# Token blocks taken one by one between the mixture of experts and attention

## The edit

It has these parts:

- SP reads back only the first outputs (`y0`); ACT issues the reads of the second ones (`y1`) from its own queue, in both layers.
- In both layers ACT scales `y0` by the first weight, and DVE adds `y1` times the second weight into it. In layer 1 DVE then adds the sum to z in a step of its own (`residual1`); before, it added both products to z directly.
- DVE and PE take the steps (combine, transpose, residual, hidden state, statistics, normalising, projection) in an order that interleaves the blocks.
- The fill of `kp` is split in two: all but the scatter buffers is filled before the scatters have landed, the rest after.
- GpSimd fills its value buffers right after the scatters, ahead of the powers, and adds the output bias `bo` to z after the first values rather than before them.
- The transposes of the first normalisation use banks 4 and 5, before 6 and 7.

```diff
+        YT_AT = sum(int(np.prod(shape)) for shape, dt in tile_bufs[:-1])
@@ SP, combine_loads
                 for j in range(NBLK):
-                    for k in range(2):
-                        at = DUMP + N * k + BLK * j
-                        sp.dma_start(y_pairs[m][:, k, TB * j:TB * (j + 1), :], ...).then_inc(y_ld[j], 16)
+                    at = DUMP + BLK * j
+                    sp.dma_start(y_pairs[m][:, 0, TB * j:TB * (j + 1), :], ...).then_inc(y_ld[j], 16)
@@ GpSimd, attention
-                power(norm1[l].var, norm1[l].rstd, l)
-                pool.wait_ge(moe[l].comb, NBLK * (l + 1))
+                if l == 1:
+                    for k in range(YT):
+                        pool.wait_ge(sct[k], 2 * SCT[k])
                 pool.memset(v, 0.0).then_inc(s.vinit, 1)
...
-                for j in range(NBLK):
-                    pool.wait_ge(norm1[l].hn, NBLK * l + j + 1)
-                    zb = z[:, TPB + TB * j:TPB + TB * (j + 1), :]
-                    pool.tensor_tensor(zb, zb, mid(row(f"bo{l}"), TB), ALU.add).then_inc(s.zb, 1)
+                power(norm1[l].var, norm1[l].rstd, l)
...
                 values(0, 0)
                 values(1, 1)
+                for j in range(NBLK):
+                    zb = z[:, TPB + TB * j:TPB + TB * (j + 1), :]
+                    pool.tensor_tensor(zb, zb, mid(row(f"bo{l}"), TB), ALU.add).then_inc(s.zb, 1)
@@ ACT, end of token_moe
-                if m == 0:
-                    ...
+                for k in range(YT):
+                    act.wait_ge(sct[k], (m + 1) * SCT[k])
+                for j in range(NBLK):
+                    at = DUMP + N + BLK * j
+                    act.dma_start(y_pairs[m][:, 1, TB * j:TB * (j + 1), :], ...).then_inc(y_ld[j], 16)
+                act.wait_ge(prep[m].we, m + 1)
+                y0 = y_pairs[m][:, 0]
+                for t in range(NT):
+                    if t % TB == 0:
+                        act.wait_ge(y_ld[t // TB], (m + 1) * Y_LD)
+                    act.activation(y0[:, t, :], y0[:, t, :], ACT.Copy, scale=pair[:, 2, t:t + 1]
+                                   ).then_inc(x.w2k, 1)
@@ DVE, after the first mixture
-                    dve.memset(kp[:].bitcast(F32), TWO_ONES).then_inc(g.pad, 1)
+            dve.memset(keys[:, 0:YT_AT], TWO_ONES).then_inc(g.pad, 1)
+            for k in range(YT):
+                dve.wait_ge(sct[k], SCT[k])
+            dve.memset(keys[:, YT_AT:], TWO_ONES).then_inc(g.pad, 1)
@@ DVE
+            def combine(m, j):
+                y0, y1 = y_pairs[m][:, 0], y_pairs[m][:, 1]
+                for t in range(TB * j, TB * (j + 1)):
+                    dve.wait_ge(moe[m].w2k, NT * m + t + 1)
+                    ins = dve.scalar_tensor_tensor(out=y0[:, t, :], in0=y1[:, t, :], scalar=pair[:, 3, t:t + 1],
+                                                   in1=y0[:, t, :], op0=ALU.mult, op1=ALU.add)
+                ins.then_inc(moe[m].comb, 1)
+            def residual1(j):
+                dve.wait_ge(moe[1].comb, NBLK + j + 1)
+                zj = z[:, TPB + TB * j:TPB + TB * (j + 1), :]
+                dve.tensor_tensor(zj, zj, y_pairs[1][:, 0, TB * j:TB * (j + 1), :], ALU.add).then_inc(g.z_ok, 1)
@@ DVE, attention
-                statistics(n1, 0)
-                statistics(n1, 1)
-                normal(n1, 0)
-                statistics(n1, 2)
-                normal(n1, 1)
-                project(0)
-                statistics(n1, 3)
-                rest(0, 0)
+                def known(j):
+                    dve.wait_ge(g.z_ok, NBLK * l + j + 1)
+                    statistics(n1, j)
+
+                combine(l, 0)
+                if l == 0:
+                    combine(0, 1); residual0(0); combine(0, 2); residual0(1); hidden(0); known(0)
+                    combine(0, 3); hidden(1); normal(n1, 0); residual0(2); known(1); hidden(2)
+                    residual0(3); normal(n1, 1); project(0); known(2); rest(0, 0); hidden(3); rest2(0, 0)
+                else:
+                    residual1(0); known(0); combine(1, 1); residual1(1); normal(n1, 0); known(1)
+                    combine(1, 2); normal(n1, 1); residual1(2); project(0); combine(1, 3)
+                    rest(0, 0); known(2); rest2(0, 0); residual1(3)
                 normal(n1, 2)
-                rest2(0, 0)
+                known(3)
                 normal(n1, 3)
                 value(0)
@@ PE, after the first mixture
-            (all 16 transposes of y0, then all 16 products with weff)
+            turn_y(0)
+            turn_y(1)
+            pe.wait_ge(g.mix, B * E)
+            hidden(0)
+            turn_y(2)
+            hidden(1)
+            turn_y(3)
@@ PE, attention
-                transpose(norm1[l], 0, 6)
-                transpose(norm1[l], 1, 6)
+                transpose(norm1[l], 0, 4)
+                if l == 0:
+                    hidden(2)
                 pe.wait_ge(norm1[l].hT, NBLK * l + 1)
                 project(0)
-                transpose(norm1[l], 2, 6)
-                transpose(norm1[l], 3, 6)
+                if l == 0:
+                    hidden(3)
+                transpose(norm1[l], 1, 4)
+                transpose(norm1[l], 2, 4)
+                transpose(norm1[l], 3, 4)
                 value(0)
```

More of the change, by code:

```diff
@@ L341, in combine_loads @@
                 for j in range(NBLK):
-                    for k in range(2):
-                        at = DUMP + N * k + BLK * j
-                        sp.dma_start(y_pairs[m][:, k, TB * j:TB * (j + 1), :],
-                                     y_dram[m][at:at + BLK, :].rearrange("(t p) d -> p t d", p=P)
-                                     ).then_inc(y_ld[j], 16)
+                    at = DUMP + BLK * j
+                    sp.dma_start(y_pairs[m][:, 0, TB * j:TB * (j + 1), :],
+                                 y_dram[m][at:at + BLK, :].rearrange("(t p) d -> p t d", p=P)).then_inc(y_ld[j], 16)
             def attention(l):
@@ L355, in queries_keys @@
                     else:
-                        sp.wait_ge(g.pad, 3)
+                        sp.wait_ge(g.pad, 4)
                     sp.dma_start(qp[MROW:MROW + MROWS, r, :], qp[2 * 32:2 * 32 + MROWS, r, :]).then_inc(s.qk_ld, 16)
@@ L632, in token_moe @@
                         nonlinear(n + 1)
-                if m == 0:
[L634 to L640, removed]
+                for k in range(YT):
+                    act.wait_ge(sct[k], (m + 1) * SCT[k])
+                for j in range(NBLK):
+                    at = DUMP + N + BLK * j
+                    act.dma_start(y_pairs[m][:, 1, TB * j:TB * (j + 1), :],
+                                  y_dram[m][at:at + BLK, :].rearrange("(t p) d -> p t d", p=P)).then_inc(y_ld[j], 16)
+                act.wait_ge(prep[m].we, m + 1)
[5 more added lines that the diff above has]
+                                   ).then_inc(x.w2k, 1)
             prepare(0)
@@ L650, in normal @@
                     act.wait_ge(norm1[l].tr, NBLK * l + j + 1)
-                    act.activation(hT[:, j * BLK:(j + 1) * BLK], bank[6 + j % 2][:], ACT.Identity, bias=col("ln1_b", l),
+                    act.activation(hT[:, j * BLK:(j + 1) * BLK], bank[4 + j % 2][:], ACT.Identity, bias=col("ln1_b", l),
                                    scale=col("ln1_w", l)).then_inc(norm1[l].hT, 1)
@@ L995, in token_moe @@
                             mix(i)
+            def combine(m, j):
                 y0, y1 = y_pairs[m][:, 0], y_pairs[m][:, 1]
-                if m == 0:
-                    for k in range(YT):
-                        dve.wait_ge(sct[k], SCT[k])
-                    dve.memset(kp[:].bitcast(F32), TWO_ONES).then_inc(g.pad, 1)
[L1002 to L1019, removed]
@@ new lines, in combine, with residual0 @@
+                for t in range(TB * j, TB * (j + 1)):
[3 more added lines that the diff above has]
+                ins.then_inc(moe[m].comb, 1)
+            def residual0(j):
+                v = xTs[:, j * BLK:(j + 1) * BLK]
+                dve.wait_ge(g.yT_mm, j + 1)
+                dve.tensor_tensor(v, v, bank[j][:], ALU.add).then_inc(g.x1, 1)
@@ new lines, in hidden @@
+            def hidden(j):
+                dve.wait_ge(g.z_mm, j + 1)
+                dve.tensor_tensor(z[:, TPB + TB * j:TPB + TB * (j + 1), :],
+                                  bank[4 + j][:].rearrange("p (t o) -> p t o", t=TB), mid(row("bias"), TB), ALU.add
+                                  ).then_inc(g.z_ok, 1)
+            def residual1(j):
+                dve.wait_ge(moe[1].comb, NBLK + j + 1)
+                zj = z[:, TPB + TB * j:TPB + TB * (j + 1), :]
+                dve.tensor_tensor(zj, zj, y_pairs[1][:, 0, TB * j:TB * (j + 1), :], ALU.add).then_inc(g.z_ok, 1)
@@ L1131, in attention @@
                 n1 = norm1[l]
-                statistics(n1, 0)
-                statistics(n1, 1)
-                normal(n1, 0)
-                statistics(n1, 2)
-                normal(n1, 1)
-                project(0)
-                statistics(n1, 3)
```

(62 more changed lines are left out.)

## The computation

```python
x = x + L0_ffn(L0_cond(x, cond_8))        # mixture of experts, top 2 of 8, SiLU gate
x = L1_cond(x, cond_8)                    # one 128x128 matrix per sequence, plus bias
for l in range(2):
    x = x + attn(ln(x))                   # 16 heads of 8, causal softmax, 256 keys
    h = ln(x)
    x = x + (token_moe, seq_moe)[l](h)    # layer 0: top 2 of 8 per token; layer 1: per sequence
```

## Where the time went without the edit

| what | value |
|---|---|
| time, median of 3 runs | 815.04 us (814.49 to 815.99) |
| profiled execution, its own time | 817.21 us |
| profiled execution, span | 815.4 us |
| PE busy | 635.6 us, 78% |
| DVE busy | 479.3 us, 59% |
| ACT busy | 331.9 us, 41% |
| POOL busy | 206.3 us, 25% |
| mean granted clock of TensorE | 0.874 |

### Its profile

How to read it: one execution, slowest core, us unless ns; L and a number is a source line. 1 busy time by engine, 2 the same in 40 slices (tenths; PEclk the granted TensorE clock), 3 DMA queues, 4 the chain that set the end, 5 groups by cost and what they waited for, 6 DMA issues and landing times.

```text
span 815.4 us, 15163 instructions
## 1 busy us (share of the span) xinstructions
PE 635.6 (78%) x4698; PEld 453.6 (56%) x4698; DVE 479.3 (59%) x1226; ACT 331.9 (41%) x658; POOL 206.3 (25%) x244
## 2 busy tenths in 40 slices
PE   4549999993468999978439998804699998856897
PEld 3526676663346656655416666603466665635775
DVE  5858888876766666634663333356766665551322
ACT  1114444443104565545116555502165555533452
POOL 1324566641340000001026776506000000110000
PEclk9559999996678999989559999965899999876999
DMA  7950111114033454610001111141232322004441
GB/s 240 358 159 27 41 43 43 41 37 114 6 99 74 128 153 132 191 34 28 27 17 40 51 53 50 36 114 49 70 81 77 79 64 60 2 1 129 144 138 55
DMA packets 64891, 66.91 MB, mean 82 GB/s; under 512 B 8697, under 2 KB 54881, under 8 KB 62881
## 3 DMA queue, kind: packets, MB, share of 16 engines
q1 hardware_dynamic: 59840, 55.94, 23.4%
q0 software_dynamic: 4992, 10.23, 4.6%
HBM read 51.02 MB, written 14.60 MB: 80 GB/s over the span
## 4 chain that ended last, share of the span: by engine, by line
PE 61%; DMA 12%; DVE 11%; SPq 6%; issue 5%; ACT 3%; POOL 1%; DVEq 0%; ACTq 0%; POOLq 0%; PEldq 0%
PE bank L1313 14%; PE bank L1333 8%; PE bank L1413 5%; DMA kp<-qk_dram 4%; PE bank L1395 4%; PE bank L1322 4%; PE bank L1573 4%; PE bank L1426 3%; PE bank L1582 3%; PE bank L1416 3%; DMA qk_dram<-arena 2%; PE bank L1398 2%; PE bank L1444 2%; DVE hn L821 2%; SPq L368 1%
## 5 line engine op out<-in xcount | busy, mean ns | idle before, releaser
L1076 DVE TENSOR_REDUCE arena<-bank 128x2 f32<-128x512 f32 (+1 forms) x192 | 127.4, 686 | 58.3 <-PE bank L1398 58.1
L669 ACT ACTIVATE arena<-bank 128x512 f32<-128x512 f32 x192 | 100.6, 599 | 75.9 <-PE bank L1416 75.5
L1395 PE MATMUL bank<-kp,qp 128*128 128x256 bf16 (+1 forms) x512 | 77.5, 257 | 21.2 <-DMA kp<-qk_dram 9.3
L1413 PE MATMUL bank<-qp,kp 128*128 128x256 bf16 (+1 forms) x512 | 74.3, 260 | 8.6 <-DMA qp<-mT 8.6
L1313 PE MATMUL bank<-arena,kp 128*128 x156 | 77.2, 619 | 1.6 <-issue 0.9
L1395 PEld LDWEIGHTS bank<-kp,qp 128*128 128x128 bf16 x512 | 40.1, 102 | 54.9 <-issue 20.8
L486 POOL TENSOR_TENSOR rstd<-var,half 128x4 f32<-128x4 f32 x20 | 22.0, 1098 | 181.2 <-DVE var L815 164.0
L1250 PE MATMUL bank<-ident,hn 128*128 128x128 f32 x80 | 19.2, 388 | 57.7 <-DVE hn L821 52.7
L964 DVE TENSOR_TENSOR arena<-bank,side 128x512 f32<-128x512 f32 x39 | 27.0, 692 | 62.5 <-PE bank L1313 62.5
L1416 PE MATMUL bank<-mask_k,ident_bf 128*128 128x256 bf16 (+1 forms) x192 | 62.7, 326 | 0.0
L1398 PE MATMUL bank<-mask_q,ident_bf 128*128 128x256 bf16 (+1 forms) x192 | 62.5, 325 | 0.0
(11 more groups left out here) (216 smaller groups left out, 1285.5 us busy)
## 6 DMA issues: line engine op xcount, KB each, us to landing
arena<-in_e_w SPq DMA_DIRECT2D x32, 256.0 KB, 2.8
qk_dram<-arena SPq DMA_DIRECT2D x16, 384.0 KB, 2.8
wide<-b_dram SPq DMA_DIRECT2D x1, 4096.0 KB, 12.1
arena<-y_dram SPq DMA_DIRECT2D x16, 256.0 KB, 4.8
wide<-in_e_w SPq DMA_DIRECT2D x16, 256.0 KB, 3.5
qp<-qk_dram SPq DMA_DIRECT2D x16, 192.0 KB
kp<-qk_dram SPq DMA_DIRECT2D x16, 192.0 KB
arena<-in_W1a SPq DMA_DIRECT2D x8, 256.0 KB, 7.1
```

Of the source, the lines that this page charges most:

```text
L669: act.activation(prob[:, gr % 2, t * BLK:(t + 1) * BLK], bank[4 + t][:], ACT.Exp, scale=ATT_SCALE).then_inc(s.exp, 1)
L1076: dve.tensor_reduce(mmax[:, int(u >= 4), h:h + n], bank[2 + u % 2][:].rearrange("p (h k) -> p h k", h=n), AX.X, ALU.max).then_inc(s.red, 1)
L1395: pe.matmul(dst[:, j * keys:(j + 1) * keys], qp[:, r, h + t * P:h + (t + 1) * P], kp[:, r, h:h + keys], start=(j == 0), stop=False, skip_g ...
L1413: pe.matmul(dst[:, j * width:(j + 1) * width], kp[:, r, h + kt * P:h + (kt + 1) * P], qp[:, r, h + kt * P:h + S], start=(j == 0), stop=Fal ...
```

## A guess before measuring

Both seams between mixture of experts and attention were taken as latency chains through the first queries and keys, then transfers. Gains of 7 + 5 = 12 us, less 1 us, gave 804 us, range 799.5 to 809.5.

## Measured

Change in run time: -1.8%.

The changed kernel takes 800.65 us (median of 4 runs, 800.17 to 801.45) against 814.83 us before (4 runs, 814.49 to 815.99): ratio 0.9824, 95% interval 0.9807 to 0.9842, so 14.2 us less.

The account below looks back on a forecast made before the run.

Parts of the forecast that it names:

- What bounds the seam: Both seams: waits run from last scatter to first queries and keys, then only through transfers; bringing these forward brings attention forward.
- Layer 0, forecast 7 us: Seam of layer 0: earlier fill and interleaved blocks end the first queries and keys near 215.7 us, 7 us earlier.
- The second sequence's parts: Layer 0: values and the second sequence's parts come about 5.5 us earlier, which just suffices.
- Layer 1, forecast about 5 us: Seam of layer 1: first queries and keys 6.4 us earlier, block 3's normalising only 4 us, so about 5 us gained.
- The 1 us taken off: Both seams: 1 us less gain, for waits between blocks and for both engines' memsets overlapping.
- The early part of the fill: Layer 0: 4864 of 6144 elements, about 4.1 us, start at 188.2 us; the rest ends near 193.5 us, before 197.4.
- fit idle time: Between mixture and attention: the added ACT issues and GpSimd's later biases fit idle time; no size given.
- The way to slower: One loop of attention: TensorE's granted clock falls from 0.95 to 0.85, busy 127.7 to 142.7 us, kernel 819 us; slower 0.02.

## Looking back

### Why the prediction was right in its direction and range, and 3.3 us too high

Below, a seam is the stretch between a mixture of experts and the attention behind it, and its way is the time from the start of the last scatter to the first product of the loop of attention. The main cause of the 14.2 us is the interleaving of the blocks on DVE and PE: none of it is left without the interleaving. And it gives all of it only because GpSimd's fills and biases were moved out of the way of DVE's normalisation of the last block. With the interleaving alone undone in both layers the kernel took 814.86 us against 815.33 us for the kernel before on the same chip, a ratio of 0.9987 (0.9953 to 1.002). With the interleaving kept and GpSimd's old order put back it took 807.58 us: about half of the gain. Whether the interleaving needs ACT's scaling of the first outputs was not tried.

- **What bounds the seam.** The prediction said that the chain runs over the last part of the queries and keys of sequence 0 and then through transfers alone, so that whatever brings that part forward brings the loop forward. This held: measured from the last scatter, that part ended 8.1 us (layer 0) and 6.1 us (layer 1) earlier, and the loop began 8.2 and 5.7 us earlier. Both together are 13.95 us. It held with little room: in layer 1 the second sequence's parts ended last, about 0.5 us after the first sequence's transfers. The sequences behind kept the lead there: the last part of the queries and keys of sequences 1, 2 and 3 came 4.7, 5.4 and 5.7 us earlier.

- **Layer 0, forecast 7 us, measured 8.2 us.** The forecast summed DVE's old durations block by block and had the last part of sequence 0 end 27.2 us after the last scatter; it ended after 26.3 us. Which wait of the layout was too long the runs do not show. What they do show is how small the waits were: from the first combine to the end of that part DVE idled for 1.35 us in all, 0.52 and 0.48 us of it ahead of two steps, and in 8 us of the seam, at a granted clock of 0.99, it was busy for 7.90 us. With all reads on one queue the clock there was 0.57, the eight instructions of block 2's hidden state took 1.91 us instead of 1.16 us, and DVE waited 0.92 us for them. So a lower clock in the seam could have brought the forecast's size. The second sequence's parts came 5.7 us earlier, forecast 5.5 us, and were ready 39.7 us after the last scatter, 0.25 us before their store began: they just sufficed, as forecast.

- **Layer 1, forecast about 5 us, measured 5.7 us.** The forecast had the store of the second sequence's queries and keys to `qk_dram` wait until DVE had made their parts, since the last block would be normalised only 4 us earlier. The parts came 4.7 us earlier and did end last, and the store started 36.65 us after the last scatter instead of 42.40 us.

- **The 1 us taken off for waits between blocks and for both engines' memsets overlapping.** The part for the memsets was wrong. DVE's fill of 4864 elements took 4.11 us while GpSimd filled 3072 elements beside it, 0.84 ns per element, the same as the 5.18 us for 6144 elements that DVE took with GpSimd idle. The waits between blocks were there, 0.52 and 0.48 us in layer 0, yet both layers gained more than their terms, 13.95 us against 12 us, so nothing had to be taken off.

- **The early part of the fill.** The prediction let it free DVE at 193.5 instead of 197.4 us. The first combine started only 1.8 us earlier, 7.1 instead of 8.8 us after the last scatter, because its data had not landed sooner. Put back behind the scatters it lengthened the way by 1.67 us, with a clock of 0.79 instead of 0.99 in the same 8 us, so a part of the 1.67 us may be the clock's. With the interleaving undone the early fill was worth nothing, since the landing of the last block then set the end of the combine.

- **GpSimd's moves "fit idle time".** The prediction said so of GpSimd's later biases and left its earlier fills out. This step missed what the moves do. The sum used 1.1 us for every normalisation, though the last one took 3.26 us in the kernel before, beside GpSimd's fill. Before, that cost nothing: with the interleaving undone and GpSimd's new order kept, the last normalisation took 1.10 us in both layers, and the ways were still 61.2 and 55.1 us. Interleaved, the normalisation of block 3 is itself on the chain, and with GpSimd's old order it took 5.06 us instead of 1.11 us, which made the two ways 3.0 and 4.75 us longer. The forecast number held by luck in this step: it had counted the stall as gone without a word on it. The Trainium skill, page "SBUF — State Buffer", section "Who interferes with whom", says that DVE and GpSimd share one pair of SBUF ports, that it is held for a whole instruction, and that a `tensor_scalar` may enter a mode that needs it while an operation of DVE with at most one SBUF input outside that mode does not. The rows agree: the `tensor_scalar` rows were stretched, the first of them to 3.54 us with only GpSimd's fills put back, ending 0.08 us after GpSimd's second fill; DVE's memset was not; and the `tensor_tensor` of two SBUF inputs beside GpSimd's memset kept its 0.69 us, as the same section has it for a GpSimd operation that only writes.

- **The way to slower.** The forecast named a lower granted clock in the loop of attention, 819 us. It did not happen: the first 141 us of the loop had 0.95 before and after in layer 0, with 127.7 and 126.7 us of busy PE, and 0.95 and 0.96 in layer 1.

### What to carry to other kernels

Where a seam runs through block-wise steps of several engines, ask what the first unit of the next stage needs, and let only that stand ahead of it; a head start at the front of the seam is worth something only once the steps behind it no longer wait for the last block. When a stretch of the chain gets shorter, look again at what was hidden beside it: here a stall of 2.2 us on a branch that had slack grew to 4 us when the branch became the chain, and took back about half of the gain. Work moved to "idle time" of GpSimd has to be placed against DVE's `tensor_scalar` operations on SBUF, not only against GpSimd's own gaps. Such a stall shows as a long row and not as idle time, so compare the durations of equal rows.

### What the runs showed of the hardware that was not expected

- Four `tensor_scalar` operations of 128x128 f32 on DVE took 1.11 us alone, 3.26 and 4.11 us beside GpSimd memsets, 3.97 us beside GpSimd additions of 128x512 elements, and 5.06 us where they met both. The first of them by itself took up to 3.54 us instead of 0.34 us, and there ended 0.08 us after a GpSimd memset.
- A `tensor_tensor` of two SBUF operands (0.69 us) and a memset (0.84 ns per element) on DVE were not slowed by a GpSimd memset.
- The granted clock in the same 8 us of the seam, counted from the last scatter, was 0.99 in the changed kernel, 0.79 with the whole fill of `kp` behind the scatters and 0.57 with all reads on one queue. The way was 1.67 and 1.65 us longer in the last two; how much of that is the clock's and how much the edit's stays open.
- Reading back with two queues instead of one did not make the first pair of transfers land earlier: in layer 1 the first combine came 7.88 us after the last scatter with two queues, and 7.04 us with one. The second combine of layer 0 came after 8.84 us with two and 9.30 us with one.
- The parts of the kernel that no experiment touched took between 688.8 and 699.2 us in ten profiled executions, shortest at a mean granted clock of 0.897 and longest at 0.874.
